# The set-up of a fused tokenizer, attention and expert-lookup kernel: constants filled on POOL, a first convolution that waits only for its weights, and one key block placed earlier

## The diff under test

- The three fills of the key stack (zeros in the padding and in rows 96 to 127, then ones in rows 96 to 98) are issued by POOL instead of VectorE, ahead of its gathers, and counted in a new semaphore. TensorE waits for them ahead of the first row chunk of supertile 0.
- VectorE fills the values after it has added the linear bias column.
- The first convolution (`tok(0)`) waits for three copies of tap weights, and ScalarE's copy of it for VectorE's fourth step. The sub-key bias products and their copies stand between `tok(0)` and `tok(1)`. VectorE's last step is waited for ahead of the value products and their copy of chunk 0.
- SyncE issues the six transfers of `place_keys(5)` ahead of `store_keys(6)`.

```diff
-SETUP_DVE = 17
+SETUP_DVE = 14
+SET_COLS = 4
+SETUP_POOL = 3
...
+                place_keys(NCH - 2)
                 store_keys(NCH - 1)
-                place_keys(NCH - 2)
                 place_keys(NCH - 1)
...
+            pool.memset(kst[:, :, NTOK:NPAD], 0.0).then_inc(set_pool, 1)
+            pool.wait_ge(set_pool, 1)
+            pool.memset(kst[SHIFT:P, :, 0:NTOK], 0.0).then_inc(set_pool, 1)
+            pool.wait_ge(set_pool, 2)
+            pool.memset(kst[SHIFT:SHIFT + 3, :, 0:NTOK], 1.0).then_inc(set_pool, 1)
             gather(0, True, P)
...
# ScalarE (the copies of the bias products move from setup into build)
-                if zero(b):
-                    act.wait_ge(set_dve, SETUP_DVE)
+                def sub_biases():
+
+                    act.wait_ge(set_pe, 3)
+                    bs4 = brf[:, 0:FH * 2 * NE].rearrange("p (h c e) -> p h c e", h=FH, c=2)
+                    for i, bk_ in enumerate((bank[0], bank[1], UP, MISC)):
+                        c, hh = i // 2, i % 2
+                        act.activation(bs4[:, 4 * hh:4 * hh + 4, c, :], bk_[0:3, :].rearrange("p (h e) -> p h e", e=NE),
+                                       ACT.Copy).then_inc(set_act, 1)
+
+                act.wait_ge(set_dve, SET_COLS)
                 tok(0)
+                sub_biases()
                 tok(1)
...
                     act.wait_ge(v_ready, b * NCH + c + 1)
+                    if c == 0:
+                        act.wait_ge(set_dve, SETUP_DVE)
...
# VectorE
-                step(dve.memset(kst[:, :, NTOK:NPAD], 0.0))
-                step(dve.memset(kst[SHIFT:P, :, 0:NTOK], 0.0))
-                step(dve.memset(kst[SHIFT:SHIFT + 3, :, 0:NTOK], 1.0))
-                step(dve.memset(vals_sb[:, :, :], 0.0))
-                step(dve.memset(v4[:, 0:NT - 1, :, E:E + 1], 1.0))
-                step(dve.memset(v4[0:NTOK - (NT - 1) * P, NT - 1, :, E:E + 1], 1.0))
                 step(dve.memset(mneg[:, :, :], 0.0))
                 step(dve.memset(ones3[:, :], 1.0))
...
                 step(dve.tensor_tensor(cols[:, 2:3], PV[:, 0:1], cols[:, 3:4], ALU.add))
+                step(dve.memset(vals_sb[:, :, :], 0.0))
+                step(dve.memset(v4[:, 0:NT - 1, :, E:E + 1], 1.0))
+                step(dve.memset(v4[0:NTOK - (NT - 1) * P, NT - 1, :, E:E + 1], 1.0))
...
# TensorE (the bias products move from setup into build)
-                pe.wait_ge(set_dve, SETUP_DVE)
...
+                pe.wait_ge(set_act, 3)
+                tok(0)
+                sub_biases()
+                tok(1)
                 pe.wait_ge(set_act, 11)
-                tok(0)
-                tok(1)
...
                         pe.wait_ge(v_copied, b * (NCH + 1) + c)
+                    else:
+                        pe.wait_ge(set_dve, SETUP_DVE)
...
                 if att and not taken:
 
+                    pe.wait_ge(set_pool, SETUP_POOL)
                     for i in range(2 * NCH):
                         row_chunk(0, i)
```

More of the change, by code:

```diff
@@ L365, in early_fusion @@
         set_dve = sem("set_dve")
+        set_pool = sem("set_pool")
         slab_in = [sem("slab_in0"), sem("slab_in1")]
@@ L819, in setup @@
                                    ACT.Copy).then_inc(set_act, 1)
[L820 to L825, removed]
             def build(b):
@@ L1485, in tok, with sub_biases @@
                         last.then_inc(tok_ready, 1)
+                def sub_biases():
+                    where = (bank[0], bank[1], UP, MISC)
+                    pe.wait_ge(set_act, 7)
+                    for h in range(FH):
+                        for c in range(2):
+                            r = slice(64 * c, 64 * c + 64)
+                            last = pe.matmul(where[2 * c + h // 4][0:3, (h % 4) * NE:(h % 4 + 1) * NE], fb[r, h, :], fk[r, h, :],
+                                             start=True, stop=True)
+                    last.then_inc(set_pe, 1)
+                pe.wait_ge(set_act, 3)
+                tok(0)
+                sub_biases()
+                tok(1)
                 pe.wait_ge(set_act, 11)
-                tok(0)
-                tok(1)
                 for c in range(NCH):
```

## What the kernel has to compute

```python
def reference(x, txt, ...):
    h = tok_ref(x, conv_w, conv_b, lin_w, lin_b)      # (4, 3136, 128)
    h = jnp.concatenate([h, txt], axis=1)             # (4, 3264, 128)
    h = h + attn_ref(layernorm(h), Wq, Wk, Wv, bq, bk, bv, Wo, bo)
    h = h + ffn_ref(layernorm(h), ffn_Wq, ffn_bq, keys, w_down_embed, w_up_embed)
    return h

# attn_ref: 8 heads of 16, softmax(Q K^T / 4) V, then Wo
# ffn_ref:  q = x Wq^T + bq; the best 8 of 128 sub-keys in each half, the best 8 of the 64 pairs,
#           gathered rows of two tables, GELU, softmax weights, sum
```

## The kernel as it stood

| | us |
|---|---|
| median of 3 runs | 8941.27 |
| lowest, highest | 8929.94, 8950.03 |
| the profiled execution's own time | 8927.66 |
| its span in the profile | 8925.8 |
| TensorE busy (share of the span) | 7734.4 (87%) |
| VectorE busy | 7646.2 (86%) |
| ScalarE busy | 5491.8 (62%) |
| POOL busy | 6408.8 (72%) |

### Its profile

The page is one execution under the profiler, slowest core; times in us unless marked ns, Lnnn a source line. Parts: engine busy times, 40 slices in busy tenths (PEclk is TensorE's granted clock), DMA queues, the critical chain, the costliest instruction groups (busy, mean ns, idle before and its releaser), DMA issues.

```text
span 8925.8 us, 202874 instructions
## 1 busy us (share of the span) xinstructions
PE 7734.4 (87%) x47971; PEld 3278.9 (37%) x47971; DVE 7646.2 (86%) x36497; ACT 5491.8 (62%) x13569; POOL 6408.8 (72%) x6660
## 2 busy tenths in 40 slices
PE   6988889889889888888888988988988888888873
PEld 3433333333333333333333333333333333333331
DVE  5888888888888898889898888888888888888873
ACT  1666666666666666666566666666666666666652
POOL 0377777777777777777767777777777777777777
PEclk8999999999999999999999999999999999999996
DMA  4143443435434444433633433434453333333332
GB/s 99 56 123 113 116 118 114 119 115 132 125 100 116 119 116 115 119 115 115 150 89 115 120 115 115 120 115 116 128 132 95 111 111 113 111 112 112 111 106 82
DMA packets 579089, 1009.35 MB, mean 113 GB/s; under 512 B 240313, under 2 KB 359036, under 8 KB 577660
## 3 DMA queue, kind: packets, MB, share of 16 engines
q0 software_dynamic: 315392, 856.06, 33.4%
q1 hardware_dynamic: 262396, 138.57, 6.2%
HBM read 948.35 MB, written 45.71 MB: 111 GB/s over the span
## 4 chain that ended last, share of the span: by engine, by line
PE 32%; DVE 29%; POOL 18%; issue 17%; ACT 1%; SPq 1%; DVEq 1%; DMA 0%; ACTq 0%; POOLq 0%
POOL gathered L791 18%; DVE mxp L1167 8%; PE bank L1553 7%; PE bank L1674 7%; PE bank L1704 5%; PE bank L1578 5%; DVE gathered L1101 4%; DVE shared L1302 3%; PE bank L1596 2%; DVE xd L1101 2%; DVE shared L1297 2%; PE bank L1632 2%; DVE p L1321 1%; DVE oneh L1338 1%; DVE picked L1340 1%
## 5 line engine op out<-in xcount | busy, mean ns | idle before, releaser
L791 POOL DMA_INDIRECT gathered<-in_table,idx x6656 | 6408.6, 963 | 2501.4 <-issue 2046.8
L919 ACT ACTIVATE probs<-bank 128x512 f32<-128x512 f32 x5408 | 3162.3, 593 | 2252.5 <-PE bank L1704 2149.8
L1167 DVE TENSOR_REDUCE mxp<-bank 128x1 f32<-128x512 f32 (+1 forms) x5824 | 3477.6, 634 | 487.1 <-PE bank L1578 414.6
L1578 PE MATMUL bank<-key_stack,query_stack 96*128 96x512 bf16 (+1 forms) x5824 | 2071.8, 375 | 787.5 <-DVE mxp L1167 686.5
L887 ACT ACTIVATE gathered<-gathered,gv 128x128 f32<-128x128 f32 x6656 | 2352.5, 392 | 236.0 <-DVE gv L1149 217.7
L1704 PE MATMUL bank<-query_stack,key_stack 128*128 128x256 bf16 x10816 | 2115.5, 281 | 84.9 <-issue 80.6
L1553 PE MATMUL bank<-gathered,idf 128*128 128x512 f32 x3328 | 1949.9, 672 | 180.4 <-ACT gathered L887 167.5
L1101 DVE CUSTOM_DVE_ANT_0 gathered<-x2c,gathered 128x128 f32<-128x128 f32 x6656 | 1804.2, 279 | 252.1 <-DMA gathered<-in_table,idx 249.7
L1674 PE MATMUL bank<-probs,values 128*32 128x256 f32 x21632 | 1929.2, 405 | 0.1
L1704 PEld LDWEIGHTS bank<-query_stack,key_stack 128*128 128x128 bf16 x10816 | 878.7, 102 | 2009.3 <-issue 1653.9
L1578 PEld LDWEIGHTS bank<-key_stack,query_stack 96*128 96x128 bf16 x5824 | 578.8, 99 | 1189.8 <-DVE mxp L1167 973.9
(11 more groups left out here) (158 smaller groups left out, 4469.7 us busy)
## 6 DMA issues: line engine op xcount, KB each, us to landing
gathered<-in_table,idx POOLq DMA_INDIRECT x6656
piece_slab<-in_x SPq DMA_DIRECT2D x36, 560.0 KB
query_stack<-q_parts SPq DMA_DIRECT2D x1248, 16.0 KB
key_stack<-key_cols SPq DMA_DIRECT2D x144, 84.0 KB
q_parts<-qparts SPq DMA_DIRECT2D x52, 192.0 KB
key_cols<-piece_parts SPq DMA_DIRECT2D x42, 168.0 KB
hres<-h_rows SPq DMA_DIRECT2D x52, 128.0 KB
out_rows<-ostage SPq DMA_DIRECT2D x104, 64.0 KB
```

What stands on the lines that cost most here:

```text
L791: pool.indirect_dma_start(gat[0:rows, (j % RING) * PAIR + k, :], None, table, bass.IndirectOffsetOnAxis(ap=idx[a][0:rows, col:col + 1], ax ...
L919: act.activation(probs[:, n % 4, :], SCORES[n % 2][:, :], ACT.Exp, scale=E ** -0.5)\
L1167: dve.tensor_reduce(mxp[:, a, c:c + 1], ROWS[turn][:, 0:CW[c]], AX_X, ALU.max).then_inc(r_free, 1)
L1578: pe.matmul(ROWS[turn][:, 0:CW[c]], qst[0:SROWS, head, a * P:(a + 1) * P], kst[0:SROWS, head, c * CH:c * CH + CW[c]], start=True, stop=Tru ...
```

## Measured

The kernel now needs 0.58% less time.

The kernel after takes 8886.12 us (median of 4 runs, 8885.34 to 8894.55) against 8940.62 us before (median of 4, 8929.94 to 8950.03): 54.5 us less, a ratio of 0.9942 with a 95% interval of 0.9924 to 0.9959 (37 to 68 us). About 30 us had been expected (8941.3 to 8911, the range down to 8896).

The account below looks back on a forecast made before the run. The start was taken as TensorE bound by VectorE's fills and bias chain. 31.5 - 3.5 + 2.3 + 1 = 31 us, less 1 us for VectorE being late for chunk 0, gave 8911 us, range 8896 to 8928.

Parts of the forecast that it names:

- The convolution starts 31.5 us earlier: Set-up, TensorE: the first convolution needs only tap weights and begins near 27.2 us instead of 58.65, 31.5 us earlier.
- 3.5 us for the bias products: Set-up, TensorE: the bias products placed between the first convolution's two halves add 3.5 us.
- 2.3 us for the clock: First convolution's 48 matmuls: without idle time the granted clock stays at 1.00, giving back 2.3 us.
- The bias chain on VectorE ends before chunk 0 wants VectorE, or is 1 us late: Set-up, VectorE: bias chain ends near 54 us, chunk 0's values want it near 63; 1 us deducted for lateness.
- Placing block 5 before block 6's store: Key placement: block 5 fills a 6 us wait but queues ahead of block 6's store; about 1 us gained, -1 to 3.
- The rival, that POOL is eight times slower at the fills and VectorE waits behind it: Set-up fills: first scores near 265 us instead of 192, about 9010 us; chance of a slower time 0.04.
- the wait takes half the gain: Set-up, called more likely than the 9010 us case: POOL only delays VectorE's bias chain, half the gain lost; no separate chance.
- a shift of the start to reach the end whole: Whole kernel: the change acts only in the first 192 us; later supertiles keep their work, so the start's gain carries through.

Follow-up runs that it names:

- its start held back: Kernel after plus one more POOL fill of ones already there, the first convolution held until it is done; 8913.07 us, ratio 0.9978 against the kernel before.

## Looking back

### Why the prediction was right about the start and wrong about the time

**The main cause of the outcome.** The change made the kernel 54.5 us faster, and it did so in two ways of similar size. 30.0 us are the earlier start: the first scores begin at 161.55 us instead of 191.57. Some 25 us are a side effect of taking three steps out of VectorE's set-up: everything behind them lies three steps earlier in its program, and the loops then run faster. With the fills moved to POOL and nothing else the kernel took 8906.4 us (6 runs), against 8934.7 us for the kernel before; with three fills of 0.1 us put in their place on VectorE it took 8931.6 us (10 runs), against 8933.4 us.

**The two terms add up over all runs.** The eight traces fall into two groups, by nothing but the number of VectorE's set-up steps (times in us; the last column is the profiled span less the begin of the first scores):

| VectorE's steps | kernel | first scores | from there to the end |
|---|---|---|---|
| 17 | before | 191.57 | 8734.2 |
| 17 | before, second trace | 189.65 | 8745.4 |
| 17 | before, three small steps on POOL and TensorE's wait | 190.15 | 8743.7 |
| 17 | after, the fills back on VectorE | 168.39 | 8740.1 |
| 17 | before, the fills on POOL, three small fills on VectorE | 188.29 | 8739.7 |
| 14 | after | 161.55 | 8722.0 |
| 14 | after, its start held back | 195.30 | 8710.7 |
| 14 | before, the fills on POOL | 187.39 | 8717.1 |

The means are 24 us apart, and the slowest with 14 steps is 12 us below the quickest with 17. The medians say the same. The kernel after with its start held back had its first scores 3.7 us later than before and was 21.7 us faster, which is 25.4 us for the place of the loops. The fills on POOL alone had scores 4.2 us earlier and were 28.3 us faster, 24 us for the place. The kernel after has both: 30.0 + 25 = 55 us. That 54.5 us were measured is closer than the runs allow to say: the interval is 37 to 68 us, and against the later runs of the kernel before the gain is 47 to 49 us, which leaves 17 to 19 us for the place.

Of the 30.0 us of the start, 23.2 came with the reordering alone (the kernel after with the fills back on VectorE); having the fills on POOL as well gives the other 6.8.

**The convolution starts 31.5 us earlier, less 3.5 us for the bias products, plus 2.3 us for the clock.** Right, and in part by luck, as the errors cancel: 30.24 - 1.91 + 2.04 gives 30.4 us, where 30.3 were forecast. It began at 28.41 us and not 27.2, since TensorE's first 80 matmuls took 11.73 us instead of 10.57. That is spread between executions and not the change: the second trace of the kernel before has 11.56 us. The bias products took 1.91 us and not 3.5; TensorE now comes to them without an idle time and at a granted clock of 1.00, where before they came after 2.17 us of idle time and the granted clock from 29 to 34 us was 0.66. The granted clock stays at 1.00, which is the upper of its two levels, 2.4 GHz, where it had been 0.50 from 38 us to the start of the convolution, and 0.53 in its first 5 us.

**The bias chain on VectorE ends before chunk 0 wants VectorE, or is 1 us late.** Right. It ended at 55.8 us, against 54 forecast, since a cast was held by POOL for 2.7 us. TensorE idled for 0.7 us ahead of chunk 0, and of the 30.4 us, 29.6 were left at the last row store. In the run with the fills back on VectorE the chain came 2.9 us later; TensorE then idled for 4.8 us and did its next matmuls at half the clock (1.2 GHz), and the scores came 6.8 us later.

**Placing block 5 before block 6's store gains about 1 us, between -1 and 3.** Not shown: the 0.4 us read from the two traces are less than the 1.5 us by which kernels with the old order differ there among themselves.

**The rival, that POOL is eight times slower at the fills and VectorE waits behind it (about 9010 us), or that the wait takes half the gain.** VectorE does wait, but POOL is not so slow. It fills bfloat16 at VectorE's speed (26112 elements a partition in 21.85 us, VectorE 21.82). Its three fills took 44.2 us and VectorE's 33.0, because VectorE wrote the zeros as half as many 32-bit words; so they were over at 45.1 us. But they hold VectorE's casts from SBUF to SBUF: 10.14 us instead of 0.23, 4.07 instead of 1.35, and 11.20 us in the kernel with the fills on POOL alone. There the convolution still waits for the chain, and so it gained 2.8 us of the 11.6 that, by my estimate, the move of 33 us of fills would give without the hold. The fills of the values (3.10 us on VectorE in both kernels), which ran beside POOL's third fill, were not held. The Trainium skill, page "SBUF — State Buffer", section "Who interferes with whom", says that VectorE's casts in a mode with two ports and GpSimd's instructions share a pair of ports (GpSimd is POOL), and the one that comes second is blocked for the whole of the other's instruction. The traces agree in the blocking, with the numbers above; the ports and the mode no run here shows.

**"The supertiles behind it keep their work, so I expect a shift of the start to reach the end whole."** This is the step that failed. The work is the same, but the supertiles' time is not when the program in front of them changes its length. The forecast had no term for it, and it came to about 25 us. In the first image the kernel with the fills on POOL alone needs 163.5 us a supertile (1308.06 us for eight) and the same kernel with three small steps more on VectorE 164.6 (1316.92 us for eight); in the traces the second stands 2.5 us behind at 480 us, 10 us after the first image, 20 after the second, 24 after the third and at the end. Over the same eight supertiles the three traces with 14 steps have 162.9 to 163.8 us each, the five with 17 steps 164.5 to 165.0.

How the 25 us come about stays open. Of the 23.5 us by which the spans of these two traces differ (8928.0 and 8904.5), 0.9 are the start, VectorE is busy for 8.9 us longer (7636.9 against 7628.0) with the same instructions but for 0.3 us, and its waits put down to issue are 5.9 us longer, most of it ahead of `mxp`. The rest, some 8 us, is waits for other engines. The gaps at fixed places in the turns explain 0.5 us a supertile in the first image (0.67 ahead of `ostage` and `gathered`, against 0.2 ahead of `ln`), and nothing over the whole span, where others take their place (11.6 us with 14 steps, 11.1 with 17). Whether another length would be better still was not tried.

The shift itself did reach the end whole where the steps were 17 in both: with the fills back on VectorE the scores came 23.2 us earlier and the time was 23.2 us less. Between the kernel after and the same with its start held back, the scores are 33.7 us apart and the medians only 27; the record does not say whether that is the spread of the runs.

The Trainium skill, page "Runtime: NRT & Kernel Launch", section "Instruction fetch mechanics", says that an engine's instructions are fetched in blocks ahead of their use, and that a taken branch to a target outside the blocks at hand stalls the engine until the block is there. By that rule the place of a loop in its program decides what its turns wait for, and gaps once a turn at fixed places, which move with three steps, fit it. The traces do count transfers of instructions (496 and 805 packets in the kernel before, 496 and 806 in the kernel after), but no run here shows that a gap waits for one of them.

### What to carry to other kernels

Where engines run long loops, a change of a few instructions ahead of them can move the time by as much as the change was meant to gain: here three steps of 0.1 us were worth 25 us of 8930. Before such a gain or loss is put down to the idea, make the old program as long as the new one with small steps, and compare the gaps put down to issue in both traces. A shift of the start went to the end in full where VectorE's program kept its length (23.2 of 23.2 us). Moving fills to POOL is free only as long as VectorE's casts are not on the path while they run.

### What the runs showed of the hardware that I had not expected

- VectorE's program three steps shorter: 25.2 us less over 52 supertiles (8931.58 to 8906.40 us); three steps more on POOL and one wait more on TensorE: nothing that can be measured (ratio 1.0003, 0.9994 to 1.0013).
- POOL's fill of 3x26112 bf16 took as long as that of 32x26112, 21.85 us, and as VectorE's of 3x26112, 21.82 us; VectorE's zeros over 32 partitions, written as half as many 32-bit words, took 10.94 us.
- VectorE's casts that became ready during a POOL fill ended shortly after it in every trace with the fills on POOL: 0.1 us after it for the cast of 0.23 us, 1.2 us for the cast of 1.35 us.
- After 4.77 us without a matmul TensorE's granted clock was 0.50 for the next 8 us (64 to 72 us, the kernel after with the fills back on VectorE).
